# Local attention: where the mask is added, and the order of the values products

### Which function is being tuned?

```python
def local_attention(q, k, v):
    b, h, n, d = q.shape
    w = n // WINDOW
    bq = q.reshape(b, h, w, WINDOW, d) * QK_SCALE
    ...
    bk, bv = (look_around(bk), look_around(bv))      # own window and the one before: 128 keys
    bt = jnp.arange(n).reshape(w, WINDOW)
    btp = jnp.pad(bt, ((1, 0), (0, 0)), constant_values=-1)
    btk = jnp.concatenate([btp[:w], btp[1:]], axis=1)
    sim = jnp.einsum('bhwid,bhwjd->bhwij', bq, bk)
    i = bt[:, :, None]
    j = btk[:, None, :]
    mask = (i < j) | (i > j + WINDOW) | (j == -1)
    sim = jnp.where(mask, -jnp.finfo(sim.dtype).max, sim)
    attn = jax.nn.softmax(sim, axis=-1)
    out = jnp.einsum('bhwij,bhwjd->bhwid', attn, bv)
    return out.reshape(b, h, n, d)
```

### What does the change do?

The mask becomes two 128x128 f32 patterns. The four mask products of each step go, and a score product starts its bank afresh. In place of one TENSOR_REDUCE for each head of the pair, VectorE runs four `tensor_tensor_reduce` on 128x128 tiles: each adds the mask to the scores, writes the sum into `PR` (SBUF) and leaves the row maximum. The subtraction then reads `PR` rather than the bank. In steps of hp 1 and 3 (from g = 2) and of hp 2 (from s = 6) both values products stand together ahead of the sum of squares and the scores; before, the second followed the scores. In steps of hp 0 from g = 2, ScalarE evacuates the transposed output ahead of the inverse norm. The mask's copy and the bf16 identity at the start go.

```diff
-    even, odd = [np.tile(a, (2, TILES)) for a in (np.roll(seen, WIN, 1), seen)]
+    even, odd = np.roll(seen, WIN, 1), seen
     first = even.copy()
     first[:, WIN:2 * WIN] = -1e30
-    mask = np.concatenate([even, odd, first], 1)
+    mask = np.concatenate([np.concatenate([a, odd], 0) for a in (even, first)], 1)
...
-        MASK = cols(3 * C // 2).bitcast(BF16)
-        IDENTB = cols(P // 2).bitcast(BF16)
+        MASK = cols(2 * P).rearrange("p (k n) -> p k n", k=2)
...
-            sp.dma_start(OT[:, 0:3].rearrange("p h n -> p (h n)"), ins["mask"]).then_inc(mask_in, 16)
+            sp.dma_start(flat(MASK), ins["mask"]).then_inc(mask_in, 16)
...
-                def masks(s, n):
-                    c = s // HP % NCH
-                    if n == 0:
-                        pe.wait_ge(mask_done, 1)
-                    after(pe, pt_evac, 2 * n)
-                    for r, kind in ((0, 0 if c else 2), (1, 1)):
-                        for e in range(2):
-                            h = slice(e * DH, (e + 1) * DH)
-                            mm(bank[3 + e][r * WIN:(r + 1) * WIN, :], IDENTB[h, h], MASK[h, kind * C:(kind + 1) * C],
-                               start=True, stop=False, skip_group_check=True)
-
                 def scores(s, n):
                     hp = s % HP
                     pe.wait_ge(unit_done, n + 1)
+                    after(pe, pt_evac, 2 * n)
...
-                                      start=False, stop=True, skip_group_check=True)
+                                      start=True, stop=True)
...
-                    if s >= 2:
-                        masks(s - 2, n - 2)
+                    filled = g >= 2 and hp in (1, 3) or hp == 2 and s >= 6
                     if s >= 3:
                         values(s - 3, n - 3, 0)
+                    if filled:
+                        values(s - 3, n - 3, 1)
...
-                    elif s >= 3:
+                    elif s >= 3 and not filled:
                         values(s - 3, n - 3, 1)
...
-                masks(31, n - 1)
...
                         copy_out(s, n)
+                        if hp == 0 and g >= 2:
+                            evacuate_out(s - 4, n - 4)
                         inverse_norm(n)
...
-                    if s >= 4:
+                    if s >= 4 and not (hp == 0 and 2 <= g and s < STEPS):
                         evacuate_out(s - 4, n - 4)
...
-                def maximum(n):
+                def maximum(s, n):
+                    c = s // HP % NCH
                     dve.wait_ge(s_mm, n + 1)
+                    after(dve, pt_mm, 2 * n)
+                    if n == 0:
+                        dve.wait_ge(mask_in, 16)
                     for e in range(2):
-                        nc.vector.tensor_reduce(mx[:, e], by_row(bank[3 + e][:]), AX.X, ALU.max).then_inc(s_max, 1)
+                        for t in range(TILES):
+                            last = nc.vector.tensor_tensor_reduce(
+                                by_row(PR[:, e])[:, t], bank[3 + e][:, t * P:(t + 1) * P], MASK[:, 1 if t == c == 0 else 0],
+                                1.0, -3e38, ALU.add, ALU.max, mx[:, e, t:t + 1])
+                        last.then_inc(s_max, 1)
...
                 def subtract(n):
-                    after(dve, pt_mm, 2 * n)
                     for e in range(2):
                         dve.wait_ge(s_max, 2 * n + e + 1)
-                        TT(by_row(PR[:, e]), by_row(bank[3 + e][:]), wide(mx[:, e], P), ALU.subtract).then_inc(s_sub, 1)
+                        TT(by_row(PR[:, e]), by_row(PR[:, e]), wide(mx[:, e], P), ALU.subtract).then_inc(s_sub, 1)
...
-                if k == 0:
-                    dve.wait_ge(mask_in, 16)
-                    nc.vector.tensor_copy(MASK, OT[:, 0:3].rearrange("p h n -> p (h n)"))
-                    nc.vector.tensor_copy(IDENTB, ident).then_inc(mask_done, 1)
```

More of the change, by code:

```diff
@@ L281, in macaron_kernel @@
         x_base = sem("x_base")
-        mask_done, pool_init, x_ffn, x_ssm, x_unit = [sem(n) for n in (
-            "mask_done", "pool_init", "x_ffn", "x_ssm", "x_unit")]
+        pool_init, x_ffn, x_ssm, x_unit = [sem(n) for n in (
+            "pool_init", "x_ffn", "x_ssm", "x_unit")]
         e_done, u_mm, u_evac, u_evac_dve, a64_done, state_zero, state_mm, state_scan = [sem(n) for n in (
@@ L1719, in ffn @@
                     if s >= 2:
-                        maximum(n - 2)
+                        maximum(s - 2, n - 2)
                         subtract(n - 2)
@@ L1748, in ffn @@
                     norm_chunks(mix, first_plain, [0])
-                maximum(n - 1)
+                maximum(31, n - 1)
                 subtract(n - 1)
```

### What did one profiled run look like?

How to read it: one execution, slowest core, us unless ns; L and a number is a source line. 1 busy time by engine, 2 the same in 40 slices (tenths; PEclk the granted TensorE clock), 3 DMA queues, 4 the chain that set the end, 5 groups by cost and what they waited for, 6 DMA issues and landing times.

```text
span 1207.2 us, 25908 instructions
## 1 busy us (share of the span) xinstructions
PE 1027.0 (85%) x9070; PEld 634.1 (53%) x9070; DVE 721.1 (60%) x1625; ACT 688.8 (57%) x1301; POOL 524.5 (43%) x405
## 2 busy tenths in 40 slices
PE   4789999999998876899999999999729978745995
PEld 1345554554555354355555555555329964325985
DVE  0568677777776653577676676777654423554442
ACT  2566685686583562676576566565416636623652
POOL 2655545545441532545444344342355530253442
PEclk9899999999999977999999999999859988856998
DMA  9895434444433600544434344341412240011223
GB/s 345 250 298 150 102 77 106 105 117 107 97 89 83 70 2 2 124 106 112 102 89 106 90 106 92 87 107 45 166 49 62 64 118 1 18 40 45 65 66 118
DMA packets 88511, 120.02 MB, mean 99 GB/s; under 512 B 20064, under 2 KB 72032, under 8 KB 87488
## 3 DMA queue, kind: packets, MB, share of 16 engines
q1 hardware_dynamic: 81824, 96.30, 33.1%
q0 software_dynamic: 6272, 20.44, 4.6%
q10 hardware_dynamic: 288, 1.63, 0.3%
HBM read 62.66 MB, written 22.11 MB: 70 GB/s over the span
## 4 chain that ended last, share of the span: by engine, by line
PE 61%; ACT 16%; issue 9%; DVE 6%; DMA 4%; POOL 2%; SPq 1%; DVEq 0%; ACTq 0%; POOLq 0%
PE banks L952 6%; PE banks L942 6%; PE banks L591 6%; PE banks L662 5%; PE banks L676 5%; PE banks L751 3%; PE banks L637 3%; PE banks L620 3%; ACT arena L1187 3%; PE banks L669 3%; PE banks L721 2%; POOL moe_rows L2009 2%; PE banks L726 2%; DMA arena<-arena 2%; ACT arena L1197 2%
## 5 line engine op out<-in xcount | busy, mean ns | idle before, releaser
L2037 POOL TENSOR_TENSOR arena<-arena 128x1024 f32<-128x1024 f32 x64 | 150.8, 2357 | 337.3 <-DVE arena L1640 333.5
L2026 POOL TENSOR_TENSOR arena<-arena 128x1024 f32<-128x1024 f32 x64 | 150.7, 2355 | 42.1 <-ACT arena L1187 42.1
L1179 ACT ACTIVATE arena<-banks,arena 128x512 f32<-128x512 f32 x128 | 80.6, 680 | 95.2 <-PE banks L669 94.8
L591 PE MATMUL banks<-arena 128*128 128x512 f32 x256 | 128.2, 625 | 6.3 <-DVE arena L1559 5.9
L1632 DVE TENSOR_REDUCE arena<-banks 128x4 f32<-128x512 f32 x128 | 82.5, 686 | 81.3 <-PE banks L620 80.7
L2016 POOL DMA_INDIRECT moe_outs<-arena x78 | 81.5, 1045 | 101.0 <-DVE arena L1878 88.1
L1382 ACT ACTIVATE arena<-banks,arena 128x128 f32<-128x128 f32 x312 | 89.3, 369 | 59.1 <-PE banks L942 58.8
L2009 POOL DMA_INDIRECT moe_rows<-arena x64 | 63.4, 990 | 120.5 <-DVE arena L1613 102.8
L1640 DVE TENSOR_TENSOR arena<-arena 128x1024 f32<-128x1024 f32 x64 | 78.1, 1221 | 28.0 <-DMA arena<-arena 28.0
L1192 ACT ACTIVATE arena<-banks 128x1024 f32<-128x1024 f32 x64 | 65.7, 1026 | 45.5 <-PE banks L591 44.6
L952 PE MATMUL banks<-arena 128*128 x624 | 86.6, 281 | 5.9 <-ACT arena L1382 5.4
(11 more groups left out here) (221 smaller groups left out, 1937.0 us busy)
## 6 DMA issues: line engine op xcount, KB each, us to landing
arena<-arena SPq DMA_DIRECT2D x256, 128.0 KB, 3.7
arena<-rstd SPq DMA_DIRECT2D x128, 256.0 KB, 4.2
moe_rows<-arena POOLq DMA_DIRECT2D x12, 903.0 KB, 6.1
arena<-moe_rows SPq DMA_DIRECT2D x78, 64.5 KB
arena<-in_rot SPq DMA_DIRECT2D x4, 1024.0 KB, 11.3
arena<-in_mw SPq DMA_DIRECT2D x2, 2048.0 KB, 10.8
arena<-moe_outs SPq DMA_DIRECT2D x16, 256.0 KB, 4.7
arena<-ssm_a SPq DMA_DIRECT2D x4, 512.0 KB, 5.8
```

What stands on the lines that cost most here:

```text
L591: mm(bank[k], w_qkv[d][:, w0:w0 + P], src, start=True, stop=True).then_inc(proj, 1)
L2026: nc.gpsimd.tensor_tensor(TA[:, n % 2], RAW, ROTV[:, :, 0, c * C:(c + 1) * C], ALU.mult).then_inc(cos_done, 1)
L2037: nc.gpsimd.tensor_tensor(TA[:, n % 2], TA[:, n % 2], TB, ALU.add).then_inc(rot_sum, 1)
```

### How long did it take before?

| | before |
|---|---|
| median of 3 runs | 1206.35 us (1200.55 to 1206.53) |
| profiled execution, its own time | 1208.95 us |
| span in the profile | 1207.2 us |
| busy: PE / weight load / DVE / ACT / POOL | 85 / 53 / 60 / 57 / 43% of the span |
| mean granted TensorE clock | 0.929 of full |
| PE busy in 100 to 200 us (first attention stage) | 96.42 of 100 us |
| DVE busy in 100 to 200 us | 72.97 of 100 us |
| PE busy in 640 to 740 us (second attention stage) | 96.68 of 100 us |
| DVE busy in 640 to 740 us | 70.82 of 100 us |

### What was predicted before the run?

TensorE was taken as the bound, helped by hand-offs to ScalarE and VectorE. About -0.65 us a cycle gave -8 us over 12, first steps and drains +3, mask load -2: -7 us, so 1199 us, range 1182 to 1219.

### What happened to the run time?

The edit cost 5.3% of the run time.

| | before | after |
|---|---|---|
| median, 10 runs each | 1207.25 us | 1270.27 us (1267.07 to 1278.76) |
| ratio of the times | 1 | 1.0527, 95% interval 1.0494 to 1.0560 |
| span in the profile | 1207.2 us | 1266.7 us |
| busy PE / DVE / ACT / POOL | 1027.0 / 721.1 / 688.8 / 524.5 us | 1031.9 / 841.2 / 692.7 / 559.3 us |
| mean granted TensorE clock | 0.929 | 0.919 |

What follows compares the result with a forecast made beforehand.

Steps and rivals of the forecast that it cites:

- The mask's 0.33 us are kept in hp 2 and 3: In hp 2 and 3 other products cover VectorE's longer chain, so dropping the mask products saves 0.33 us in each.
- VectorE pays some 0.9 us more a step between scores and transposes: Two reductions, 1.29 us together, become eight instructions of 0.25 to 0.30 us each, 2.0 to 2.4 us.
- hp 0 gains 0.6 us by the earlier evacuation: In hp 0 TensorE waits 0.81 us for the evacuation, which now comes earlier: estimated -0.6 us.
- hp 1 loses 0.6 us: In hp 1 ScalarE paces the start and scores come 0.7 us later, behind the second values product: estimated +0.6 us.
- The way named to a loss: Fused instruction at 0.40 us or more: VectorE ends last in hp 0, 1, 3; 1225 us; slower had chance 0.22.
- the smaller mask load: At the start, the smaller mask load and its missing copy save about 2 us.
- the first steps and drains: The first steps of each run, with less cover, and the drains give back about 3 us.

### Why was the prediction wrong?

The changed kernel took 1270.27 us where 1199 us was forecast, with a range to 1219. The main cause is an operand that the forecast didn't price: the subtraction of the row maximum now reads its scores from SBUF, not from PSUM, and so holds up GpSimd and is held up by it. Making that operand one in SBUF and nothing else, in the kernel before, gave 1267.43 us against 1206.61; moving it back, in the changed kernel (the fused instruction writes the masked sum to the PSUM bank, the subtraction reads it there, the rest of the change stays), gave 1195.68 us.

The mechanism: a subtraction with both inputs in SBUF and a GpSimd instruction that meets it don't overlap freely; whichever starts second waits. Side by side they took 1.28 us (the pair of subtractions) and 2.36 us (GpSimd's cosine product) before, 3.89 and 2.79 us after. Over the 128 subtractions the mean rose by 1414 - 681 = 733 ns, 94 us in all. Transposes, gates and residuals stand right behind, and the end came 74.6 us later than with the operand in PSUM. With GpSimd's product cut to 64 of its 512 columns, and the operand still in SBUF, the mean fell to 843 ns and the time to 1198.25 us. The 19 subtractions of the changed kernel that overlap no GpSimd instruction took 678 to 687 ns. So it is the meeting and not the operand by itself.

Part of the 74.6 us is TensorE's clock, which the forecast didn't price either. In the step shown TensorE was busy for only 1.19 us from 256 to 259; from 260 to 263 the granted clock was 0.56, and four projections took 3.11 instead of 1.88 us. The mean granted clock was 0.919 of full in the changed kernel and 0.929 with the operand in PSUM. Between the two levels, 1.2 and 2.4 GHz, the time at the lower one is twice what the mean lacks of 1: 2 x 0.081 x 1266.7 = 205 us against 2 x 0.071 x 1194.1 = 170. My estimate from these figures is that the 35 us more cost at most 18 us. In the kernel before with its operand in SBUF the clock stayed at 0.928 and 60.8 us were lost all the same.

The Trainium skill, "SBUF — State Buffer", section "Who interferes with whom", says that a VectorE instruction with two SBUF inputs contends with a GpSimd instruction that reads SBUF, and that the later one is blocked for the whole of the other. This case's trace agrees in f32: 678 ns for the shortest subtraction alone, 2.85 us in the chain for one that started at 256.39 while GpSimd's product ran on to 258.68. The section also says that a VectorE instruction with at most one SBUF input, outside the engine's 2-port performance modes, doesn't contend. The trace agrees: the subtraction of before, with scores in PSUM and the maximum in SBUF, took 680 to 684 ns though 123 of 128 overlapped GpSimd, and the fused instructions, with scores in PSUM and the mask in SBUF, took 283 to 294 ns throughout.

Step by step: hp 0 to 3 are the four pairs of heads, and their four steps make a cycle. Each step is measured from one group of score transposes to the next (us, same cycle of the first attention stage; the last column is the sum). "Fused" is the one instruction for mask and maximum, "new order" the adjacent values products and the earlier evacuation:

| kernel | hp 0 | hp 1 | hp 2 | hp 3 | cycle |
|---|---|---|---|---|---|
| before | 9.38 | 12.65 | 9.99 | 12.57 | 44.59 |
| without mask products | 9.38 | 12.65 | 9.84 | 12.56 | 44.43 |
| fused, sum in PSUM, old order | 9.38 | 12.94 | 9.85 | 12.56 | 44.73 |
| fused, sum in PSUM, new order | 8.47 | 13.12 | 9.59 | 11.99 | 43.17 |
| the change | 9.18 | 17.56 | 9.59 | 12.09 | 48.42 |

The first and last rows come from the starts of the transposes, before:

```profile
232.06 1.04 PE L669 MATMUL banks<-arena 128*128 128x128 f32 x8
241.44 1.03 PE L669 MATMUL banks<-arena 128*128 128x128 f32 x8
254.09 1.03 PE L669 MATMUL banks<-arena 128*128 128x128 f32 x8
```

and after the change, where the transposes of hp 0 are torn apart (the table counts from their first half, so hp 1's 17.56 us hold the 2.76 us to the second). Against the 13.12 us with the sum in PSUM, hp 1 has 2.7 us more between transposes and projections, 1.2 us more in the projections at the lower clock, and 0.5 us more about the gates:

```profile
247.35 1.04 PE L658 MATMUL banks<-arena 128*128 128x128 f32 x8
256.53 0.66 PE L658 MATMUL banks<-arena 128*128 128x128 f32 x4
259.29 1.12 PE L658 MATMUL banks<-arena 128*128 128x128 f32 x4 [2.10 <-DVE arena L1644]
274.09 1.04 PE L658 MATMUL banks<-arena 128*128 128x128 f32 x8
```

- "The mask's 0.33 us are kept in hp 2 and 3": wrong. Without the mask products and with nothing else changed the kernel gained 1.5 us, which is hardly clear of nothing (ratio 0.9977, 0.9952 to 1.0001); the cycle gives 0.15 us in hp 2 and 0.01 in hp 3. TensorE's share of 96% busy had been read as a bound in itself, but the masks mostly filled time in which other engines were awaited. In hp 0 ScalarE's list from the projection on (square, scaled copies, logarithm, exponential, evacuation) brings TensorE's next product 5.7 us after the projections, with or without them. In hp 2 TensorE's next step waits for ScalarE's square (3.05 us without masks, 3.20 with), in hp 3 the scores wait for VectorE's normalised queries and keys (3.90 us in both).
- "VectorE pays some 0.9 us more a step between scores and transposes": both of its halves were off. The reductions' part went from 1.20 us (327.07 to 328.27) to 1.70 us (339.51 to 341.21), 0.21 us for each fused instruction with its accumulator read, where 0.25 to 0.30 was estimated. The subtraction stands in no term of the sum: it was taken at its old time, though the diff moved its input. That is the step that failed the prediction. Its mean went from 681 to 1414 ns, 1.5 us more in each step of two subtractions.
- "hp 0 gains 0.6 us by the earlier evacuation": right in kind, 0.91 us between the two orders, 9.38 to 8.47. Only the evacuation changes its place in steps of hp 0.
- "hp 1 loses 0.6 us": right in kind, 0.47 us with the sum in PSUM (12.65 to 13.12), of which 0.29 came with the fused instructions and 0.18 with the new order. With the sum in SBUF this step took 17.56 us.
- hp 2 and 3 gained 0.40 and 0.58 us with the sum in PSUM, where 0.33 each was forecast, but mostly by the new order, which the forecast gave nothing there: 0.26 and 0.57 us against 0.14 and 0.01 without it. So it is partly luck that the forecast of -7 us is near the -10.9 us of that kernel.
- The way named to a loss, a fused instruction of 0.40 us or more and 1225 us in all, didn't happen. The loss came through the next line of the diff. That price was also low by its own terms: 2 us a cycle over 12 cycles on 1206.35 us are 1230 us.

Not settled: no kernel has one part of the new order alone, 14.9 us together. By the place where each acts, the table gives the evacuation 0.91 of the 1.56 us a cycle and the values products 0.65; that is an estimate. What the smaller mask load saves isn't shown, nor how the first steps and drains share in the rest.

### What carries over to other kernels?

When a diff moves an operand between PSUM and SBUF, read that instruction's `out<-in` again and look in the timeline for GpSimd work at that moment, even where shape and operation stay. As this trace has it, a VectorE instruction that gets its second SBUF input next to a busy GpSimd is priced as its own time plus the rest of GpSimd's instruction: 0.68 us alone, 2.85 us with 2.29 us of the product still to run. And before counting what shorter TensorE work saves, follow the other engines' lists from the last common hand-off to the next: with TensorE 96% busy in the attention stages, leaving out the 26 us of mask products gained 1.5 us.

### What did the runs show of the hardware?

- The fused add and maximum on 128x128 is two records, 287 ns and an accumulator read of 82 ns, and follows itself every 0.21 us. With its output in PSUM instead of SBUF they are 326 and 140 ns, every 0.25 us (344.08, 344.32, 344.57 us in that kernel's timeline).
- The waiting is charged to the instruction's own duration, not to idle time: the subtraction's group shows "0.0" idle in all kernels, and only its mean tells of the collision.
- GpSimd pays as well: its copy of 128x64 rose from 240 to 541 ns in the mean after the change, and took 0.70 us where it met the pair of subtractions.
- In the changed kernel TensorE's granted clock fell behind a stall. It was 1.00 from 256 to 259 us, where TensorE was busy for 1.19 us, 0.56 from 260 to 263, where it was busy throughout, and 1.00 again from 263 to 266.
